# Local attention: masks added by VectorE in a fused add-and-max, probabilities divided before the value products, values stationary in two column halves

## The edit

The mask is a 32-bit tile with one copy of each variant, and TensorE no longer writes it. VectorE adds it to each head's scores in PSUM and takes the maximum in the same instruction, four instructions for a group where one reduction stood. The exponentials add up their rows as they go (`accum_out`). VectorE divides the probabilities (128 x 1,024 for a group) before they are transposed, where it divided the outputs (128 x 256). The values are the stationary operand: each head's product writes 64 partitions of PSUM, even heads the lower and odd heads the upper half, and comes out transposed, so the transposes of the outputs are gone, and ScalarE copies the outputs once for each group. The order of the work in a step is new on VectorE, ScalarE and TensorE; ScalarE's copy of the second group's outputs stands ahead of the exponentials of the next tile.

```diff
-        mask = f.sb("mask", [P, 3, 2, 2 * P], BF16)
+        mask = f.sb("mask", [P, 3, 2 * P])
-        v = f.sb("v", [P, RING, H2, VW2])
+        v = f.sb("v", [P, RING, H2, HD2])
+        total = f.sb("total", [P, 2, HG])
+        share = f.sb("share", [P, 2, HG, 2 * P])
-        o = f.sb("o", [P, H2, HD2])
...
# VectorE
             def find_peaks(t, g):
-                nc.vector.tensor_reduce(peak[:, g, :], sc[:, 2 * g:2 * g + 2, :].rearrange("p b (j k) -> p (b j) k", j=2),
-                                        AX.X, ALU.max).then_inc(peak_done[g], 1)
+                variant = 2 if t == 0 else 1 if t % RING == 0 else 0
+                for k in range(HG):
+                    scores = sc[:, 2 * g + k // 2, 2 * P * (k % 2):2 * P * (k % 2) + 2 * P]
+                    nc.vector.tensor_tensor_reduce(scores, scores, mask[:, variant, :], 1.0, -3e38, ALU.add, ALU.max,
+                                                   peak[:, g, k:k + 1]).then_inc(peak_done[g], 1)
...
             def divide(t, g):
-                dve.wait_ge(pv_done[g], t + 1)
-                w = sc[:, 2 * g, 0:HG * VW2].rearrange("p (h d) -> p h d", d=VW2)
-                nc.vector.reciprocal(rec[:, g, :], w[:, :, HD2]).then_inc(rec_done[g], 1)
...
-                nc.vector.tensor_tensor(o[:, HG * g:HG * g + HG, :], w[:, :, 0:HD2],
-                                        rec[:, g, :].unsqueeze(2).broadcast_to([P, HG, HD2]), ALU.mult).then_inc(o_done[g], 1)
+                dve.wait_ge(p_done[g], HG * t + HG)
...
+                nc.vector.reciprocal(rec[:, g, :], total[:, g, :]).then_inc(rec_done[g], 1)
...
+                nc.vector.tensor_tensor(share[:, g, :, :], prob[:, g, :, :], rec[:, g, :].unsqueeze(2).broadcast_to([P, HG, 2 * P]),
+                                        ALU.mult).then_inc(share_done[g], 1)
...
                 find_peaks(t, 0)
                 set_bias(t, 0)
-                divide(t - 1, 1)
                 rotate(t + 1, 0)
+                normalize_keys(t + 1)
                 scale_scores(t + 1)
-                normalize_keys(t + 1)
-                multiply(t + 2, 0)
+                divide(t, 0)
                 find_peaks(t, 1)
                 set_bias(t, 1)
+                multiply(t + 2, 0)
                 multiply(t + 2, 1)
-                divide(t, 0)
                 add(t - 1)
+                divide(t, 1)
                 rotate(t + 2, 1)
                 sum_squares(t + 2)
...
# ScalarE
                         nc.scalar.activation(prob[:, g, k, :], sc[:, 2 * g + e, 2 * P * j:2 * P * j + 2 * P], ACT.Exp,
-                                             bias=bias[:, g, k:k + 1], scale=rq[:, t % 2, head:head + 1]).then_inc(p_done[g], 1)
+                                             bias=bias[:, g, k:k + 1], scale=rq[:, t % 2, head:head + 1],
+                                             accum_out=total[:, g, k:k + 1]).then_inc(p_done[g], 1)
...
-            def take_outputs(t):
-                act.wait_ge(ot_done, t + 1)
-                nc.scalar.activation(oT[:, :, :], tp[:, :].rearrange("p (a n) -> p a n", a=KC), ACT.Copy).then_inc(oT_done, 1)
+            def take_outputs(t, g):
+                act.wait_ge(pv_done[g], t + 1)
+                nc.scalar.activation(oT[:, 2 * g:2 * g + 2, :], sc[:, 2 * g, 0:2 * P].rearrange("p (a n) -> p a n", a=2),
+                                     ACT.Copy).then_inc(oT_done[g], 1)
...
             for t in range(FIRST, LAST_STEP):
-                take_outputs(t - 1)
                 take_q(t + 1)
                 take_prob(t, 0, 0)
-                take_prob(t, 0, 1)
                 take_k(t + 1)
                 exponents(t, 1)
+                take_prob(t, 0, 1)
                 raise_squares(t + 2)
+                take_outputs(t, 0)
                 take_prob(t, 1, 0)
                 take_prob(t, 1, 1)
+                take_v(t + 2)
                 take_tile(t + 3)
-                take_v(t + 2)
+                take_outputs(t, 1)
                 exponents(t + 1, 0)
...
# TensorE
             def score(t, g):
                 if t:
-                    pe.wait_ge(o_done[g], t)
+                    pe.wait_ge(oT_done[g], t)
-                for e in range(2):
-                    nc.tensor.matmul(sc[:, 2 * g + e, :], identb[:, :], mask[:, variant, :, :].rearrange("p j k -> p (j k)"),
-                                     start=True, stop=False)
                 for j in range(2):
                     for e in range(2):
...
                         last = nc.tensor.matmul(sc[:, 2 * g + e, 2 * P * j:2 * P * j + 2 * P], qT[side, t % 2, a, :],
-                                                kT[side, a, lo:hi + 1:hi - lo, :], start=False, stop=j == 1)
+                                                kT[side, a, lo:hi + 1:hi - lo, :], start=True, stop=True)
...
             def turn_prob(t, g):
                 for e in range(2):
-                    pe.wait_ge(p_done[g], HG * t + 2 * e + 2)
+                    pe.wait_ge(share_done[g], t + 1)
...
             def weigh(t, g):
-                for e in range(2):
-                    pe.wait_ge(probT_done[g], 2 * t + e + 1)
-                    for j in range(2):
-                        head = 2 * j + e
-                        for k, tile in enumerate(pair(t)):
-                            last = nc.tensor.matmul(sc[:, 2 * g, VW2 * head:VW2 * head + VW2], probT[:, g, e, 2 * j + k, :],
-                                                    v[:, tile, HG * g + head, :], start=k == 0, stop=k == 1, skip_group_check=True)
+                pe.wait_ge(probT_done[g], 2 * t + 2)
+                for j in range(2):
+                    for k, tile in enumerate(pair(t)):
+                        for e in range(2):
+                            side = slice(HD2 * e, HD2 * e + HD2)
+                            last = nc.tensor.matmul(sc[side, 2 * g, P * j:P * j + P], v[:, tile, HG * g + 2 * j + e, :],
+                                                    probT[:, g, e, 2 * j + k, :], start=k == 0, stop=k == 1, skip_group_check=True)
...
-            def turn_outputs(t):
...
             for t in range(FIRST, LAST_STEP):
                 project_q(t + 2)
-                turn_outputs(t - 1)
                 score(t, 1)
                 turn_q(t + 1)
+                project_k(t + 2)
                 turn_prob(t, 0)
-                project_k(t + 2)
                 turn_k(t + 1)
                 project_outputs(t - 1)
+                project_v(t + 2)
+                turn_tile(t + 3)
                 weigh(t, 0)
-                project_v(t + 2)
                 turn_prob(t, 1)
-                turn_tile(t + 3)
                 score(t + 1, 0)
                 weigh(t, 1)
```

More of the change, by code:

```diff
@@ L1810, in window_attention @@
     HG = H2 // 2
-    VW2 = HD2 + 1
     with Frame(nc, f"win{layer}") as f:
@@ L1879, in window_attention @@
         rec_done = [f.sem(f"rec_done{g}") for g in range(2)]
-        o_done = [f.sem(f"o_done{g}") for g in range(2)]
-        ot_done = f.sem("ot_done")
-        oT_done = f.sem("oT_done")
+        share_done = [f.sem(f"share_done{g}") for g in range(2)]
+        oT_done = [f.sem(f"oT_done{g}") for g in range(2)]
         yp_done = f.sem("yp_done")
@@ L1943, in _ @@
         def _(pool):
-            nc.gpsimd.memset(mask[:, :, :, :], 0.0).then_inc(mask_made, 1)
+            nc.gpsimd.memset(mask[:, :, :], 0.0).then_inc(mask_made, 1)
             nc.gpsimd.memset(half[:, :], -0.5).then_inc(cleared, 1)
-            nc.gpsimd.memset(v[:, :, :, HD2:VW2], 1.0).then_inc(cleared, 1)
             pool.wait_ge(mask_made, 1)
-            nc.gpsimd.memset(mask[:, 2, :, P:2 * P], -1e30).then_inc(mask_made, 1)
+            nc.gpsimd.memset(mask[:, 2, P:2 * P], -1e30).then_inc(mask_made, 1)
             for variant, before in ((0, 0), (1, P)):
-                nc.gpsimd.affine_select(out=mask[:, variant, :, before:before + P], in_=mask[:, variant, :, before:before + P],
-                                        compare_op=ALU.is_ge, fill=-1e30, base=0, pattern=[[0, 2], [1, P]],
+                nc.gpsimd.affine_select(out=mask[:, variant, before:before + P], in_=mask[:, variant, before:before + P],
+                                        compare_op=ALU.is_ge, fill=-1e30, base=0, pattern=[[1, P]],
                                         channel_multiplier=-1).then_inc(mask_made, 1)
             for variant, now in ((0, P), (1, 0), (2, 0)):
-                nc.gpsimd.affine_select(out=mask[:, variant, :, now:now + P], in_=mask[:, variant, :, now:now + P],
-                                        compare_op=ALU.is_ge, fill=-1e30, base=0, pattern=[[0, 2], [-1, P]],
+                nc.gpsimd.affine_select(out=mask[:, variant, now:now + P], in_=mask[:, variant, now:now + P],
+                                        compare_op=ALU.is_ge, fill=-1e30, base=0, pattern=[[-1, P]],
                                         channel_multiplier=1).then_inc(mask_made, 1)
-            pool.wait_ge(cleared, 2)
```

(48 more changed lines are left out.)

## The program it belongs to

```python
def local_attention(q, k, v):
    b, h, n, d = q.shape
    w = n // WINDOW                                   # WINDOW = 128
    bq = q.reshape(b, h, w, WINDOW, d) * QK_SCALE     # 8.0
    bk, bv = look_around(k), look_around(v)           # the window before, and this one: 256 keys
    sim = jnp.einsum('bhwid,bhwjd->bhwij', bq, bk)
    mask = (i < j) | (i > j + WINDOW) | (j == -1)
    sim = jnp.where(mask, -jnp.finfo(sim.dtype).max, sim)
    attn = jax.nn.softmax(sim, axis=-1)
    return jnp.einsum('bhwij,bhwjd->bhwid', attn, bv)

def _layer(x, ...):
    h = shift_token(x)
    q, k, v = split(h @ wqkv)
    q, k = rotary_xpos(l2norm(q) * qs, l2norm(k) * ksc)
    x = x + local_attention(q, k, v) @ wo
    ...                                               # feed-forward
```

## Baseline

| what | value |
|---|---|
| time, median of 3 | 5334.59 us (5322.59 to 5339.57) |
| the profiled execution's own time | 5335.89 us |
| its span | 5334.1 us |
| its mean granted TensorE clock | 0.905 |
| TensorE busy, whole span | 4662.9 us (87%) |
| VectorE / ScalarE / GpSimd busy, whole span | 2353.9 / 2632.5 / 2482.8 us |
| first and last value product (L2275) | 3653.9 and 5040.6 us |
| stretch 4550 to 4700 us (second pass): TensorE busy | 150.00 us, clock 1.00 |
| the same stretch: VectorE / ScalarE / GpSimd busy | 89.62 / 80.84 / 32.32 us |

### Its profile

How to read it: one execution, slowest core, us unless ns; L and a number is a source line. 1 busy time by engine, 2 the same in 40 slices (tenths; PEclk the granted TensorE clock), 3 DMA queues, 4 the chain that set the end, 5 groups by cost and what they waited for, 6 DMA issues and landing times. The chain is left out here.

```text
span 5334.1 us, 93696 instructions
## 1 busy us (share of the span) xinstructions
PE 4662.9 (87%) x34818; PEld 3004.5 (56%) x34818; DVE 2353.9 (44%) x6179; ACT 2632.5 (49%) x4144; POOL 2482.8 (47%) x2121
## 2 busy tenths in 40 slices
PE   7978798884548999999999999968999798999899
PEld 4555444551215666666666666645777454777555
DVE  2323354235744444444444444305555333655432
ACT  3422100222327887888888888834555212555411
POOL 0012100233426999899999998962212221222142
PEclk8866699996758999999999999979999899999999
DMA  1111111213350122111111222032110111111121
GB/s 60 43 47 35 59 47 47 75 63 109 122 93 2 22 32 32 22 22 22 22 22 22 28 34 23 2 117 73 32 31 25 59 50 49 33 33 32 54 61 44
DMA packets 295413, 239.64 MB, mean 45 GB/s; under 512 B 105800, under 2 KB 278632, under 8 KB 291688
## 3 DMA queue, kind: packets, MB, share of 16 engines
q1 hardware_dynamic: 295016, 234.31, 18.5%
HBM read 157.17 MB, written 76.68 MB: 44 GB/s over the span
## 5 line engine op out<-in xcount | busy, mean ns | idle before, releaser
L1448 POOL TENSOR_TENSOR mla_low<-mla_prob 128x896 bf16<-128x896 f32 (+2 forms) x1152 | 1700.5, 1507 | 220.9 <-ACT mla_prob L1554 196.8
L1554 ACT ACTIVATE mla_prob<-mla_scores 128x1024 f32<-128x1024 f32 (+2 forms) x1152 | 1094.9, 956 | 275.9 <-PE mla_scores L1625 219.6
L1465 DVE CUSTOM_DVE_ANT_0 mla_larger<-mla_mx,mla_above 128x512 f32<-128x512 f32 (+1 forms) x1152 | 718.2, 632 | 870.5 <-PE mla_mx L1588 792.0
L1647 PE MATMUL mla_op<-mla_vs,mla_prob 128*128 128x49 bf16 x7104 | 660.1, 187 | 53.3 <-DMA mla_kd<-kd_d 28.6
L1544 ACT ACTIVATE mla_above<-mla_md 128x512 f32<-128x512 f32 x1024 | 611.0, 597 | 153.9 <-PE mla_md L1578 64.1
L1625 PE MATMUL mla_scores<-mla_qs,mla_ks 99*128 99x512 bf16 (+3 forms) x2304 | 678.3, 369 | 6.0 <-ACT mla_prob L1554 6.0
L1649 PE MATMUL mla_op<-mla_vs,mla_low 128*128 128x49 bf16 x7104 | 649.4, 185 | 0.0
L1647 PEld LDWEIGHTS mla_op<-mla_vs,mla_prob 128*128 128x128 bf16 x7104 | 540.8, 98 | 165.8 <-POOL mla_low L1448 36.3
L1649 PEld LDWEIGHTS mla_op<-mla_vs,mla_low 128*128 128x128 bf16 x7104 | 472.4, 98 | 198.4 <-issue 4.9
L1978 POOL TENSOR_TENSOR win_rn<-win_ssm,win_half 128x16 f32<-128x16 f32 x64 | 186.4, 2913 | 829.4 <-DVE win_ssm L2003 829.4
L1588 PE MATMUL mla_mx<-mla_ks,mla_qs 96*128 96x512 bf16 (+1 forms) x1152 | 412.8, 377 | 61.2 <-DVE mla_mpart L1474 34.9
(11 more groups left out here) (274 smaller groups left out, 7384.0 us busy)
## 6 DMA issues: line engine op xcount, KB each, us to landing
qk_d<-latent_part SPq DMA_DIRECT2D x32, 384.0 KB, 2.7
mla_qs<-qk_d SPq DMA_DIRECT2D x96, 128.0 KB, 6.7
mla_ks<-qk_d SPq DMA_DIRECT2D x96, 128.0 KB, 6.8
win_tab<-in_tables SPq DMA_DIRECT2D x64, 128.0 KB, 2.2
mid_d<-win_y SPq DMA_DIRECT2D x64, 128.0 KB, 1.7
ff_h<-mid_d SPq DMA_DIRECT2D x32, 256.0 KB, 4.1
ff_x<-mid_d SPq DMA_DIRECT2D x16, 512.0 KB, 5.2
v_d<-latent_vpart SPq DMA_DIRECT2D x8, 784.0 KB, 4.2
```

The lines of the kernel that those rows point to most:

```text
L1448: nc.gpsimd.tensor_tensor(low[:, n % RING, 0:w], x, high(x), ALU.subtract).then_inc(low_done, 1)
L1465: last = nc.vector.tensor_tensor_reduce(larger[:, at:at + w], mx[:, at:at + w], above[:, k % 2, at:at + w], 1.0, -3e38, ALU.add, ALU.max, ...
L1554: nc.scalar.activation(prob[:, n % RING, 0:width(n)], score_banks[n % 2][:, 0:width(n)], ACT.Exp, scale=float(HD1) ** -0.5).then_inc(p_don ...
L1647: nc.tensor.matmul(o, high(prob[:, n % RING, col + x:col + x + P]), vs[:, h % 2, k, :], start=n == first_of[c] and j == 0 and x == 0, stop ...
```

## Timing with the edit

Change in run time: -2.8%.

| | before | after |
|---|---|---|
| median | 5334.03 us (5322.59 to 5339.57) | 5186.3 us (5169.25 to 5193.9) |
| ratio to before | | 0.9721, 95% interval 0.969 to 0.9753 |
| span of the profiled execution | 5334.1 us | 5191.0 us |
| pitch of a tile in the attention passes | 17.07 us | 14.39 us |
| VectorE / ScalarE / TensorE busy, whole span | 2353.9 / 2632.5 / 4662.9 us | 2529.1 / 2695.6 / 4497.3 us |

A forecast was written before the change was run, and what follows sets the result against it. The prediction took TensorE to bound both attention passes; its sum of 14.3 us a tile plus small loop waits became a 15.1 us pitch. 64 tiles times 2.0 us saves 126 us, giving 5210 us, range 5135 to 5295.

The forecast's parts named there:

- That TensorE bounds the passes: Both windowed attention passes, 32 tiles each: TensorE is the limit, busy all 150 of 150 us at full granted clock.
- The masks and the turns, 1.48 us: TensorE, per tile: two pairs of mask products at 0.52 us each and the output turns at 0.44 us go away.
- The value products, estimated to shrink by 1.3 us: TensorE, per tile: pairs on two column halves overlap, so sixteen take about 1.2 us instead of 1.90; 1.3 us saved.
- TensorE's sum, 14.3 us: TensorE's work per tile after the savings on masks, output turns and value products: 14.3 us, against a 17.07 us pitch.
- VectorE's load, from 10.2 to 12.7 us: VectorE, per tile: fused adds cost 0.9 us more, the larger division 1.6 more; the load stays below TensorE's.
- The loop, counted at 14.5 to 15 us: Fixed-order way from scores through several engines back to scores: 14.5 to 15 us per tile, giving TensorE small waits.
- a pitch of 15.1: Tile-to-tile distance in the attention passes, taken as 15.1 us with small waits: 2.0 us saved on each of 64 tiles.
- The rivals for slower: Attention passes: costly fused add-and-max, or waits lowering TensorE's clock; pitch 17.8 us, about 5380 us; chance of slower 0.12.

## Afterwards

### Why the prediction was right, and where a size was off

The main cause of the measured gain is that TensorE, whose queue sets the pace of the local attention, got 2.68 us less to do in each of 64 tiles: the pitch, the distance from tile to tile in TensorE's timeline, fell from 17.07 to 14.39 us. The largest part is the value products, 1.53 us a tile, because two of them now run side by side on the two halves of the columns; the masks are 0.87 us of the pitch, and the turns of the outputs held the queue for 0.44 us. 64 times 2.68 is 171 us, of which the ends of the passes give back some 26; the medians differ by 148 us.

The prediction said this: two mask pairs and the turns of the outputs leave TensorE (1.48 us a tile), the value products in two column halves overlap (1.3 us more), VectorE gains 2.5 us and stays below TensorE, the loop through all engines costs small waits, the pitch ends at 15.1 us and the time at 5210 us, in a range from 5135 to 5295. Measured was 5186.3 us.

**That TensorE bounds the passes.** Right. For the changed kernel it is shown from three sides. With its value products made 0.98 us a tile longer by their order alone, the pitch grew by 0.98 us, to 15.37, and the kernel took 5233.9 us. With the masks put back on TensorE the pitch was 15.26 us and the time 5233.9 us, although VectorE had about 0.7 us a tile less to do (134 us busy in 150 at a pitch of 14.39 is 12.9 us a tile, 120 us at 15.26 is 12.2). With VectorE's crossed products left out, or with two exponentials of ScalarE left out, the pitch stayed at 14.39 us. For the kernel before it rests on its profile: TensorE was busy for 150 of 150 us, VectorE for 90 and ScalarE for 81.

**The masks and the turns, 1.48 us.** The masks alone, put back, cost 0.87 us of pitch instead of the 1.04 us that two pairs held the queue for before. The rest comes back in the group that now stands right ahead of the scores: with a mask pair between, a query projection held the queue for 1.82 us, with the scores right behind it 1.92. The turns of the outputs, 0.44 us, were not tried alone.

**The value products, estimated to shrink by 1.3 us.** Right mechanism, and the size was a little short: sixteen instructions went from 1.73 and 1.84 us to 1.02, so 1.53 us a tile. The prediction set its estimate of 1.2 us against 1.90 us, which is the length of the group with the tail of its last instruction; the group held the queue for 1.73 us. The overlap is whole where it happens: two instructions, one for each half, start every 0.11 us, where the kernel before started one every 0.11 us, and so does the changed kernel with neighbours in one half. The narrower shape by itself brings next to nothing. The Trainium skill, page "TensorE: Matmul & The Clock Gate", section "Measured speedup vs the span model", gives 2.38 times for three column tiles that run at once; the trace agrees in kind, with 1.75 times for groups of sixteen 32-bit instructions on two halves (1.79 us on average over 1.02 us).

**TensorE's sum, 14.3 us.** Measured 14.39. It came out right by two errors that cancel, which is luck. The products saved 0.23 us more, and TensorE's other groups got 0.33 us slower in all. The timeline of the changed kernel has the turns of probabilities behind the value products at 1.02 us where they took 0.88, the query projection behind them at 1.92 where it took 1.77, and the turns of the next tile ahead of them at 0.31 where they took 0.22. The first two groups have two new neighbours each, the value products ahead and the scores behind. By the run with the masks put back, which had 1.82 us for the query projection, about 0.10 of its 0.15 us comes with the scores right behind and 0.05 with the value products ahead. These are not waits for another engine: they are just as long in the run in which part of TensorE's and of VectorE's work is left out, here in TensorE's timeline (1.02 us from 4513.01, 1.91 us from 4516.12):

```profile
4513.01 1.09 PE L2269 MATMUL win_sc<-keep_ident,win_share 128*128 128x128 f32 x8
4514.03 1.13 PE L2258 MATMUL win_sc<-win_kT,win_qT 64*128 64x256 f32 x8
4515.10 1.09 PE L2281 MATMUL win_sc<-win_probT,win_v 128*64 128x128 f32 x16
4516.12 1.98 PE L2202 MATMUL win_qkv<-win_wqkv,win_hT 128*128 128x512 f32 x4
4518.03 1.14 PE L2258 MATMUL win_sc<-win_kT,win_qT 64*128 64x256 f32 x8
```

**VectorE's load, from 10.2 to 12.7 us.** It came to about 12.9 us (134 of 150 us at a pitch of 14.39). The division was 1,225 ns against the 1.2 us extrapolated, four add-and-max instructions take 1.66 us from the first start to the bias (4500.36 to 4502.02) where the reduction took 1.26. In no term was VectorE's product for the keys, which grew by 0.42 us.

**The loop, counted at 14.5 to 15 us, and so a pitch of 15.1.** This is the step that missed. No wait came out of it: in the changed kernel's timeline TensorE never waits within a tile. The prediction gives the loop no terms, so which of them was too long can't be told. The ring that does stand behind TensorE is 14.19 us: keys turned, key copy, the second group's exponentials, the copy of probabilities, value products, and round. With 2.1 us of TensorE's work left out the pitch fell to 14.19 us and the time was 5176.6 us; with VectorE's crossed products out too it stayed at 14.19; with half of the second group's exponentials out as well it fell to 13.10 us and 5094.6 us. The pitch of 15.1 was 0.71 us too long, 45 us over 64 tiles.

**Filling and draining, left out of the sum.** The tile view of the score banks gives the first and last starts of the value products and of the scores, pass by pass. The kernel before:

```profile
L2275 PE MATMUL win_sc<-win_v,win_probT x1024: 220/275/324, 3654.0 to 4180.1; 128*128 128x65 f32 x171
L2252 PE MATMUL win_sc<-win_kT,win_qT x512: 376/376/480, 3646.0 to 4172.4; 64*128 64x256 f32 x171
L2275 PE MATMUL win_sc<-win_v,win_probT x1024: 220/275/324, 4514.6 to 5040.7; 128*128 128x65 f32 x171
L2252 PE MATMUL win_sc<-win_kT,win_qT x512: 376/376/480, 4506.6 to 5033.0; 64*128 64x256 f32 x171
```

The kernel after:

```profile
L2280 PE MATMUL win_sc<-win_probT,win_v x1024: 272/273/391, 3666.2 to 4115.1; 128*64 128x128 f32 x171
L2257 PE MATMUL win_sc<-win_kT,win_qT x512: 376/376/480, 3654.1 to 4102.9; 64*128 64x256 f32 x171
L2280 PE MATMUL win_sc<-win_probT,win_v x1024: 272/273/324, 4448.3 to 4898.4; 128*64 128x128 f32 x171
L2257 PE MATMUL win_sc<-win_kT,win_qT x512: 376/376/480, 4436.2 to 4885.9; 64*128 64x256 f32 x171
```

From the first score product to the last value product a pass took 534.1 us before, both times, and 461.0 and 462.2 us after. That is 145 us less for the two, where 64 times 2.68 would be 171; the profiled executions differ by 143 us and the medians by 148. Of the 26 us given back, about 17 are filling and draining: from the first score product to the first value product the kernel took 8.0 us before and 12.1 after, from the last score product to the last value product 7.7 and 12.2 in the first pass. One tile's way from scores to results is longer now (division of 1,024 elements and four peaks in it), and where no other tile hides it, it costs about 9 us a pass. The other 9 us are the last steps of a pass, which have less work and were short already before: the last two were 14.5 and 11.9 us long instead of 17.07. The stage between the passes took 326.5 us before and 321.1 after. The 45 us too many in the pitch, less the 26 us at the ends, plus the 5 us between the passes, are the 24 us by which 5210 lay above 5186. So the error of the loop and that of the ends partly cancelled, and the number came closer than the sum deserved.

**The rivals for slower.** Neither came: the add-and-max costs 455 ns for 256 elements, not far more than the 424 ns of a plain operation, and the granted clock stayed at 1.00 in the passes. The place of ScalarE's second output copy is what kept the waits out. With that copy behind the exponentials, the next scores waited 1.7 us a tile for it, the pitch was 16.15 us and the time 5295.5 us. A copy of 0.38 us, in the wrong place in an engine's order, takes back 109 of 148 us.

### What to carry to other kernels

When one engine's queue is never empty, count what the change takes from that queue by the distance from start to start, and allow something for neighbours of another shape. A loop through several engines must be laid along the real order of each before it is charged, and written down term by term, or nobody can say later which term was wrong. Before taking more from the full engine, cut its work in a trial: here the next limit stood 0.2 us behind. And where one PSUM bank serves scores, transposes and results in turn, the short copy that frees it belongs ahead of long work of the same engine.

### What the runs showed of the hardware

Two 32-bit products of 64 stationary columns that write the two halves of PSUM's partitions run side by side. With neighbours in alternate halves two instructions start every 0.11 us, with neighbours in one half one does, and products of 128 stationary and 65 moving columns came at the same 0.11 us. Where the queue changes from one shape of product to another, both neighbours get a little longer. Two turns of 0.22 us took 0.31 with products of 64 stationary columns right behind them. A projection took 1.77 us among full-width work, 1.82 us behind such products with a mask pair following, and 1.92 us with the score products, which use 64 rows, following instead. The 1.92 us were the same with less work for TensorE and VectorE.

VectorE's product for the keys (L2045) grew from 682 to 1,104 ns with the same operands in SBUF. Lines of the changed kernel's timeline of all engines:

```profile
4508.69 2.90 POOL L1976 TENSOR_TENSOR win_rn<-win_ssm,win_half 128x16 f32<-128x16 f32 x1 [10.81 <-DVE win_ssm L2002]
4510.89 0.69 DVE L2028 TENSOR_TENSOR win_turned<-win_direct,win_crossed 128x512 f32<-128x512 f32 x1
4511.56 0.73 POOL L1966 TENSOR_TENSOR win_tq<-win_tab,win_scales 128x256 f32<-128x256 f32 x1
4511.73 1.10 DVE L2045 TENSOR_TENSOR win_unit<-win_turned,win_rn 128x512 f32<-128x512 f32 x1
```

The change moved it to where GpSimd multiplies its tables, until 4512.29; from there to its end at 4512.83 are 0.54 us, somewhat less than its usual 0.68. The Trainium skill, page "SBUF — State Buffer", section "SBUF: two separate sides", says that VectorE with two SBUF inputs and GpSimd take turns at a shared port pair, each for a whole instruction, and by that rule the later one waits. The trace agrees in part: the later one lost 0.42 us and the earlier one kept its 0.73. But VectorE's sum of the rotated halves (L2028), also with two SBUF inputs, took its usual 0.69 us while GpSimd's power instruction (L1976) was under way by the profile, whose spans of GpSimd are rough, so that instruction did not hold VectorE up for its whole length. The growth of the product for the keys cost nothing: with 1.2 us a tile less for VectorE the pitch was the same.
